# Rotary tables loaded into eight buffers of their own, all at once, ahead of the scan

**Profile.** How to read it: one execution, slowest core, us unless ns; L and a number is a source line. 1 busy time by engine, 2 the same in 40 slices (tenths; PEclk the granted TensorE clock), 3 DMA queues, 4 the chain that set the end, 5 groups by cost and what they waited for, 6 DMA issues and landing times.

```text
span 3071.9 us, 27792 instructions; the slowest of 8 cores (3058.3 to 3071.9 us)
## 1 busy us (share of the span) xinstructions
PE 2082.3 (68%) x9488; PEld 937.3 (31%) x9488; DVE 1094.9 (36%) x1849; ACT 602.1 (20%) x1016; POOL 38.8 (1%) x58
## 2 busy tenths in 40 slices
PE   1065666699866675999213757767997577759994
PEld 1022233244322231444111213332442223323442
DVE  4523544511115446211365054454111244453112
ACT  1032331211022321110012133302100133302100
POOL 0000000000010000000000000000000000000000
PEclk9997556699985557999556855567998855568996
DMA  4237940021359800212321300001213200001223
GB/s 89 62 42 84 109 61 28 20 77 51 60 57 108 95 1 28 69 60 78 121 80 42 39 7 1 1 28 35 76 55 48 35 0 1 1 28 55 64 65 118
DMA packets 123855, 159.73 MB, mean 52 GB/s; under 512 B 48211, under 2 KB 90708, under 8 KB 122500
## 3 DMA queue, kind: packets, MB, share of 16 engines
q0 software_dynamic: 31776, 56.62, 15.2%
q1 hardware_dynamic: 91940, 101.33, 11.4%
HBM read 201.95 MB, written 44.03 MB: 80 GB/s over the span
## 4 chain that ended last, share of the span: by engine, by line
PE 58%; DVE 22%; ACT 6%; issue 5%; DMA 5%; SPq 2%; DVEq 1%; ACTq 0%; POOLq 0%
PE psA L1634 10%; DVE UN L333 8%; PE psA L1192 8%; PE psA L1613 5%; PE psA L1617 5%; PE psB L1613 5%; PE psB L1617 5%; PE psB L971 4%; DVE attnT L333 4%; DVE Bb L333 4%; PE psA L882 4%; PE psB L1231 3%; PE psA L1344 2%; PE psB L882 2%; DMA out<-UN 2%
## 5 line engine op out<-in xcount | busy, mean ns | idle before, releaser
L333 ACT ACT_TABLE_LOAD x67 | 86.0, 1283 | 1211.0 <-PE psA L1192 369.6
L1613 PE MATMUL psB<-stg,WS 128*128 128x512 bf16 x704 | 278.7, 396 | 47.1 <-ACT stg L333 47.1
L1617 PE MATMUL psB<-stg,WS 128*128 128x512 bf16 x704 | 279.3, 397 | 0.0
L1613 PE MATMUL psA<-stg,WS 128*128 128x512 bf16 (+1 forms) x704 | 270.2, 384 | 0.0
L1617 PE MATMUL psA<-stg,WS 128*128 128x512 bf16 (+1 forms) x704 | 269.6, 383 | 0.0
L1634 PE MATMUL psA<-Bb,WS 128*128 128x512 bf16 x1024 | 233.0, 387 | 11.1 <-DVE UN L333 11.1
L1192 PE MATMUL psA<-Bb 64*128 64x128 bf16 (+3 forms) x432 | 179.3, 415 | 34.8 <-ACT probs L333 30.0
L333 ACT ACTIVATE probs<-psA 128x640 bf16<-128x640 f32 (+5 forms) x264 | 171.1, 648 | 95.1 <-PE psA L1192 66.9
L333 DVE TENSOR_TENSOR UN<-UN 128x1024 bf16<-128x1024 bf16 (+1 forms) x56 | 51.5, 920 | 358.0 <-ACT UN L333 279.5
L1231 PE MATMUL psB<-attnT,Bb 128*64 128x128 bf16 x960 | 79.1, 311 | 144.9 <-DVE attnT L333 144.9
L882 PE MATMUL psA<-stg,WS 128*128 128x512 bf16 x512 | 135.5, 427 | 35.5 <-DVE stg L333 19.9
(11 more groups left out here) (118 smaller groups left out, 2458.8 us busy)
## 6 DMA issues: line engine op xcount, KB each, us to landing
WS<-wpre SPq DMA_DIRECT2D x184, 256.0 KB, 2.9
wpre<-w1p POOLq DMA_DIRECT2D x8, 2730.0 KB, 72.5
WS<-wpre SPq DMA_DIRECT2D x96, 224.0 KB
UN<-x SPq DMA_DIRECT2D x32, 512.0 KB, 4.5
WS<-wqkv POOLq DMA_DIRECT2D x24, 512.0 KB, 6.0
wpre<-w2p POOLq DMA_DIRECT2D x4, 2730.0 KB, 147.9
out<-UN SPq DMA_DIRECT2D x16, 512.0 KB, 5.3
UN<-c_tablo POOLq DMA_DIRECT2D x8, 512.0 KB, 5.9
```

The source lines that it names most:

```text
L333: ins = f(*a, **kw)
L1613: t.matmul(rA[0:ln, tc * 512:(tc + 1) * 512], wu[:, kt * ln:(kt + 1) * ln], B.stg[kt][:, tc * 512:(tc + 1) * 512], start=(kt == 0), stop=( ...
L1617: ins = t.matmul(rG[0:ln, tc * 512:(tc + 1) * 512], wu[:, 1024 + kt * ln:1024 + (kt + 1) * ln], B.stg[kt][:, tc * 512:(tc + 1) * 512], sta ...
```

**Timings so far.**

| what | value |
|---|---|
| times of the runs | 3071.42 and 3194.22 us |
| the profiled execution's own time | 3073.42 us |
| its span, slowest core | 3071.9 us |
| spans of the 8 cores | 3058.3 to 3071.9 us |
| granted TensorE clock, mean of a core | 0.743 to 0.747 |
| TensorE matmuls busy | 2082.3 us (68%) |
| VectorE busy | 1094.9 us (36%) |
| ScalarE busy | 602.1 us (20%) |

**Computes.**

```python
xn = _layernorm(x, axis=-1)
x = x + scan_projection(xn) + local_transformer(xn)
# scan_projection: y[t] = tanh(a) * y[t-1] + b * xn[t], then y @ w_out.T + b_out
# local_transformer: DEPTH = 2 layers of
...
        q, k = rotary_xpos(q, k)     # q*cos*scale + rotate_half(q)*sin*scale, k with 1/scale
        o = local_attention(q, k, v) # window 512
        x = x + o @ wo
        h = layernorm(shift_token(x)); a, g = split(h @ w1 + b1)
        x = x + (a * gelu(g)) @ w2 + b2
```

**Patch.** The eight table loads (four high, four low) of a half all go to the SP queue, behind its x loads, each into one of the eight `Bb` buffers (float32, 128 x 1024), with no wait between them. VectorE waits once for all eight, then adds and casts the four tables. The scan writes `Bb` later, on VectorE too. GpSimd loads no table any more.

```diff
-        for k in range(4):
-            @blk.gpsimd
-            def _(g):
-
-                g = B.G
-                if B.final_done is not None:
-                    B.w(g, "gpsimd", *B.final_done)
-                if k >= 1:
-                    B.w(g, "gpsimd", B.tabadd_ev[k - 1])
-                B.ev(B.sXG, g.dma_start(
-                    out=B.un(TLO, 1024),
+
+        @blk.sync
+        def _(s):
+            if B.final_done is not None:
+                B.w(s, "sync", *B.final_done)
+            for k in range(4):
+                B.ev(B.sX, s.dma_start(
+                    out=B.Bb[2 * k][:, 0:H],
+                    in_=bass.AP(B.dc_tabhi.tensor, k * 128 * T + t0,
+                                [[T, 128], [1, H]])), 16)
+                B.ev(B.sX, s.dma_start(
+                    out=B.Bb[2 * k + 1][:, 0:H],
                     in_=bass.AP(B.dc_tablo.tensor, k * 128 * T + t0,
                                 [[T, 128], [1, H]])), 16)
-                tablo_ev[k] = B.mark(B.sXG)
-
-            @blk.sync
-            def _(s):
...
-                    B.w(s, "sync", B.tabadd_ev[k - 1])
-                B.ev(B.sX, s.dma_start(
-                    out=B.un(TLO + 1024, 1024),
-                    in_=bass.AP(B.dc_tabhi.tensor, k * 128 * T + t0,
-                                [[T, 128], [1, H]])), 16)
-                tabhi_ev[k] = B.mark(B.sX)
-
-            @blk.vector
-            def _(v):
-
-                v = B.V
-                B.w(v, "vector", tabhi_ev[k], tablo_ev[k])
-                v.tensor_add(B.un(TLO + 1024, 1024), B.un(TLO + 1024, 1024),
-                             B.un(TLO, 1024))
+            B.tabld_ev = B.mark(B.sX)
+
+        @blk.vector
+        def _(v):
+
+            v = B.V
+            B.w(v, "vector", B.tabld_ev)
+            for k in range(4):
+                v.tensor_add(B.Bb[2 * k][:, 0:H], B.Bb[2 * k][:, 0:H],
+                             B.Bb[2 * k + 1][:, 0:H])
                 B.tabadd_ev[k] = B.ev(B.sV, v.tensor_copy(
-                    B.tabsb[:, k * H:(k + 1) * H], B.un(TLO + 1024, 1024)))
+                    B.tabsb[:, k * H:(k + 1) * H], B.Bb[2 * k][:, 0:H]))
```

More of the change, by code:

```diff
@@ L604, in _ @@
                 assert ev == xn_done[tb], (ev, xn_done[tb])
-        tabhi_ev = [None] * 4
-        tablo_ev = [None] * 4
         B.tabadd_ev = [None] * 4
-        THI = 0
-        for k in range(4):
-            @blk.gpsimd
-            def _(g):
-                g = B.G
-                if B.final_done is not None:
-                    B.w(g, "gpsimd", *B.final_done)
-                if k >= 1:
-                    B.w(g, "gpsimd", B.tabadd_ev[k - 1])
-                B.ev(B.sXG, g.dma_start(
-                    out=B.un(TLO, 1024),
+        @blk.sync
```

**After the run.** The edit saved 1.3% of the run time.

| kernel | median of all runs | runs | ratio to the kernel before, 95% interval |
|---|---|---|---|
| before | 3071.12 us | 8 | 1 |
| after | 3031.71 us | 11 | 0.9871 [0.9858, 0.9884] |

The change gains 39.4 us, 1.3%.

The account below looks back on a forecast made before the run. The prediction took VectorE, waiting for low-table loads, to set the end of each half's first stage: 37.7 us of waits go, about 3 us come back as lateness, so 3073 - 35 = 3038 us, range 3020 to 3062 us.

Parts of the forecast that it names:

- VectorE sets the end there: End of each half's first stage: VectorE, not the idle TensorE, sets the end; its 37.7 us of low-table waits go.
- The term for late loads: Low-table loads of each half: 4 MB take about 20 us; lateness of the last load gives back about 3 us.
- the stretch ahead of the table loads: Before the low-table loads: the sum held no gain there, only the 37.7 us of table waits less about 3 us.
- The forecast of 35 us: Whole kernel: 37.7 us of low-table waits go, about 3 us come back, so 35 us are gained, 1.1%.
- the early start pays: Table loads of each half: started right after the last x load, they have 21.6 and 21.4 us before the first add.
- The strongest way to the other side: Granted clock: the shorter pause moves some 80 us of matmuls from full to half clock, making 3080 us.

**Why the prediction was right.**

**The main cause.** In the kernel before, the four rotary tables of a half, each loaded as a high and a low part, all went through one pair of buffers, so each pair of loads was issued only after the cast of the table before, and VectorE, which must still run the scan that TensorE's projection waits for, stood idle for the whole way of each pair but the first: 36.9 us in six places, in the mean of the cores. The change takes those waits away, and the kernel goes from 3071.12 to 3031.71 us (ratio 0.9871 [0.9858, 0.9884]). With the chain alone put back, on the new queue and in the new buffers, the ratio is 0.9988 [0.9971, 1.0006]: about 36 of the 39.4 us hang on it, with some 7 us either way.

**That VectorE sets the end there: right.** TensorE's pause ahead of the projection shrank by 20.0 and 18.1 us on core 4, whose VectorE had waited 38.2 us for tables. With the chain in the second half alone the waits there were 16.6 us and the middle time was 3049.1 us, against 3031.7 + 16.6 = 3048.3 us. The waits count in full in either half.

**The term for late loads was too large.** The forecast gave 3 us back, since the 4 MB of a half were taken to need about 20 us of the 21.4 to 21.6 us there were. On core 4 they moved at 307 GB/s with the DMA engines 97% busy, and the last byte had moved by 94 us, when the first add began. On cores 0 and 2 the second half's loads landed 22 us after the first was issued, 1.1 and 1.4 us late. So 20 us was a fair figure for the slower cores, and the lateness was 0.3 us in the mean in place of 3 us: little margin is left. The forecast set out from 127 GB/s, a rate with the gaps of the chain in it and no limit of the transfer; the short bursts inside those gaps, up to 375 GB/s in slices of 1.75 us on core 4, would have been the better row.

**A gain ahead of the tables was not in the sum.** The forecast took the stretch ahead of the table loads for unchanged. VectorE's waits for the x loads of the first half fell from 29.2 to 27.3 us in the mean of the cores: in the kernel before, the low part of the first table was loaded at 16.9 us (core 4), beside the first x loads, and now it is not. With this the sum closes to 1 us: 36.9 - 0.3 + 1.9 = 38.5 us of the 39.4 us. The forecast of 35 us came out nearly right with 2 to 3 us too much taken off and 2 us not seen. That the early load delayed the x loads is argued from the traces and not shown: no run puts it back alone, and in the second half, where it started as early, the wait for the first x block was no longer (6.9 and 7.1 us).

**That the early start pays: right, and it is the larger part.** With tables 1 to 3 loaded together but only after the first cast, the waits were 29.3 us, against 32.7 us with the chain and 0.3 us in the changed kernel, and the ratio was 0.9958 [0.9899, 1.0018]. Without a chain the same bytes still need their time; here they cost almost nothing only when they were under way behind the last blocks' statistics.

**The clock did not give anything back.** The strongest way to the other side was some 80 us of matmuls moved to half clock, for 3080 us (which holds if the 80 us are their length at half clock, 40 us more than at full; 80 us at full clock would cost 80 us more if their time doubled). The mean granted clock of a core stayed within 0.743 to 0.748, TensorE's busy time went from 2082.3 to 2081.9 us, and the lead over the kernel before never shrank: 21.6 us at the first projection, 39.4 us at the second, 42.3 us at the final transposes, in the mean of the cores.

**The way of a pair.** With both parts on the SP queue and chained, a pair of 1.05 MB cost 32.7 / 6 = 5.4 us of wait. At the 307 GB/s of loads in a row on core 4 its bytes would need 3.4 us (an estimate), so some 2 us a pair are left for the issue of the two loads (0.33 and 0.43 us on core 4), the way to the first byte and the report of the last. The Trainium skill, page "DMA: Bandwidth & Descriptors", section "Anatomy of one DMA — SWDGE (gpsimd) path", states a fixed cost of about 2.0 us for each DMA on GpSimd's path, paid mostly for the confirmation that the last byte has landed. The difference found here, on the SP queue, is of that size, though no run here splits it.

**What to carry to other kernels.**

Where a busy engine waits in a row for small loads that share one buffer, look for storage that is dead at that moment (here the scan's output, not yet written), give every load its own, and issue them behind the last input load, so that they run under work that is there anyway. Read from the timeline how long the engine is still busy between that issue and the first use, and weigh it against bytes over the rate of uninterrupted transfers, on the slowest core: here nearly all of the 4 MB had moved within about 17 us on one core and took 22 us on two others, with 21 to 22 us to spend. Separate buffers without the early start left 29.3 us of the 36.9 us of waits, and brought a quarter to a third of the gain by the ratios. Look also, with a test of its own, at what a load that starts very early, because it waits for nothing, lies beside; here this stayed open.

**What was not expected of the hardware.**

Eight loads in a row moved 307 GB/s in the first half and 287 GB/s in the second on core 4, with all eight cores loading at about the same time: nearly 5 MB in 16 us, the rest of the last x load and a first weight load among it. Cores 0 and 2 moved only 236 and 249 GB/s over the 20 us from 1547 us on; why the cores differ is open. The three pairs that were started together but late moved 243 GB/s over 15 us on core 1, a weight load among it, and had VectorE wait up to 16.9 us for their 3.1 MB; why they were slower than eight in a row on core 4 is open too. Whether the low parts came by GpSimd's or the SP queue made little difference: the six chained waits were 36.9 us by GpSimd's and 34.3 and 32.7 us in two traces all on the SP queue, 0.4 to 0.7 us a pair, and unchained they were 0.2 and 0.3 us in all.
